# Two look-ups fewer, eight gathers more, and a transposition one step earlier in a cross-network tower

## The chip, the cores and the metric

The kernel runs on one core of one Trainium2 chip. A core has TensorE (PE in the profile; its weight loads, PEld, stand apart), VectorE (DVE), ScalarE (ACT), GpSimd (POOL) and SyncE (SP), which run their own instruction rows and wait for each other by semaphores. The metric is the device time in microseconds.

## The reference

For 512 examples, one row of 16 numbers is looked up in each of 39 tables. The 39 x 16 array `e` of an example goes through two layers of a cross network, their sums over the 16 numbers join 16 dense features, and three dense layers give one number.

```python
e = jnp.stack([tbl_0[ids[:, 0]], ..., tbl_38[ids[:, 38]]], axis=1)      # 512 x 39 x 16
x0, xk, outs = e, e, []
for W in (W0, W1):                                                       # Hn = 128 each
    xk = jnp.einsum('bid,bjd,ijh->bhd', x0, xk, W.reshape(39, Hk, Hn))
    outs.append(xk)
z = jnp.sum(jnp.concatenate(outs, axis=1), axis=-1)                      # 512 x 256
h = jnp.maximum(jnp.concatenate([z, dense_ctx], 1) @ W_top1 + b_top1, 0.0)
h = jnp.maximum(h @ W_top2 + b_top2, 0.0)
y = h @ W_top3
```

Of the tables 14 have 12,500 or 125,000 rows, 25 have 1,000 or 1,250.

## The kernel before

The examples stand in 4 chunks of 128, a chunk in 4 blocks of 32; `k` counts the 16 blocks, `n` the 112 tiles, seven to a block (`t` is the tile in its block, `j` the block in its chunk, `c` the chunk).

**Head.** The rows of the large tables are fetched by GpSimd, one indirect DMA for a field and a chunk (L463), chunk after chunk in one row, with no wait but the first. For chunk 0 the 25 small tables are read whole by plain DMAs and looked up on TensorE: VectorE makes one-hot matrices of the ids (L805), and TensorE multiplies them with the tables (L720), in three sets of 8, 8 and 9 fields, of 40, 40 and 36 matmuls. Sets 0, 1 and 2 go into pair_bank, into g_bank and turn_bank, and into x_bank and g_bank. After a set ScalarE copies what was found (L1143) and VectorE picks the even or the odd row (L822).

**Later chunks.** `PARTS` says how many groups of four small fields of each chunk are looked up on TensorE in the same way (`look_up_later`, L572, 20 matmuls a group). The fields beyond `LATER * PARTS[c]` are gathered (`first_gathered`, L325). For such a look-up the ids must be spread over partitions before, by `spread_later` (L582) at the tiles in `LATE_AT`, one transpose for each field, eight in the head for each of two groups. `look_step` (L329) sets the tile of each look-up: chunk c's stand in the blocks of chunk c - 1, at tile 4, and from the second block on where `PARTS[c]` is under 3 and c over 1. VectorE makes the one-hots (L862), ScalarE and VectorE take the result (L1152, L831).

**Blocks.** For each tile TensorE selects pair sums into pair_bank (`select_pair`, L493), ScalarE squares them (L1032, L1029), ScalarE or VectorE rounds them (L1037, L870), VectorE takes the rest (L882), and TensorE multiplies both parts with the weights (`layer1`, L521 to L524), four tiles behind the selection. When a block's seven tiles are summed, ScalarE copies the sum to x1h (L1052, at tile 3 of the next block), TensorE transposes it in four pieces (`turn_x1`, L535), ScalarE copies that to x_t (L1058, at tile 5), and `contract_d` (L555) uses it. Here `u` is the tile that layer1 has come to, so u = 0 is tile 4 and u = 1 tile 5. The second cross layer (`layer2`, L592) of a chunk runs within the blocks 2 and 3 of the next one.

**Change of chunks.** In the last block of a chunk the next chunk's numbers are split into three bf16 parts: ScalarE the first (L1015) and the second (L1021), VectorE the rest (L782) and the third (L788), for the fields 0 to 32 and 32 to 39 (`CUTS`). `SPLIT_AT[c]` holds for each of the two pieces the tile of the first step and the tile of the second. Then TensorE turns the parts (`turn`, L483), for which it also waits for x_t, and the copies of it (L1010, L854) free the next chunk.

All engine rows are written out by hand in the order in which the step functions issue them; there is no scheduler.

Of the kernel before, what the change touches and what calls it, by code (L numbers as in the profile page):

```python
# [33 lines left out]
NT = -(-PAIRS // 128)  # L34
# [10 lines left out]

CUTS = (0, 32, 39)

SPLIT_AT = ((), ((1, 4), (5, 5)), ((0, 1), (3, 4)), ((0, 1), (3, 4)))

TURNS = ((0, 5), (5, 11), (11, 16))  # L50

# [27 lines left out]
E = 3 * 16  # L79
NS = 25  # L80

PARTS = (0, 3, 3, 3)
LATE_AT = (NT + 1, 2 * NT + 3, 2 * NT + 5)
IDS_HELD = 24
LOOK_AT = 4
SLOTS = LATER * sum(PARTS)
HEAD_SLOTS = 16
# [6 lines left out]
def build_tower(nc, ids, tables, pair_w_a, pair_w_b, touches, select, w1, w_top1, w_dense, w_top2, b_top2, w_top3,  # L94
                dense_t, ident_b, ident_f, own_row, ident_h, row_ids, small_tables, y):
    with ExitStack() as ctx:
        def sb(name, shape, dt=F32):
            return ctx.enter_context(nc.sbuf_tensor(name, shape, dt))
# [20 lines left out]
        later_hot = sb("later_hot", [SP, HOT, LATER, CH], BF16)  # L119
        later_low = sb("later_low", [128, LATER * max(PARTS) * D], I32)  # L120
        wt1 = sb("wt1", [128, 2, F1])
# [11 lines left out]

        later_looked = rest[:, 0:LATER * max(PARTS) * E].rearrange("b (f q d) -> b f q d", q=3, d=D)
        parts = sb("parts", [128, D, 3, M], BF16)
# [123 lines left out]
        def wait(eng, s, value):  # L259

            if value > 0:
                eng.wait_ge(s, value)
# [18 lines left out]
        def wait_whole(eng, c, f1):  # L281

            if c == 0 or PARTS[c]:
                eng.wait_ge(words_done, lookups(c) if c or f1 == M else sum(f + w <= f1 for f, w, _ in SETS))
# [32 lines left out]
        def nth(c, part):  # L317

            return sum(PARTS[:c]) + part

# [4 lines left out]
        def first_gathered(c):  # L325

            return LATER * PARTS[c] if c else NS

        def look_step(c, part):  # L329


            return ((c - 1) * NB + part + (c > 1 and PARTS[c] < 3)) * NT + LOOK_AT
# [12 lines left out]
        def later_cols(f):  # L345

            return g_bank[f // 2][:, f % 2 * 2 * E:(f % 2 + 1) * 2 * E]
# [5 lines left out]
        def turned_x1(k):  # L353

            return x1_banks[0 if k == K - 1 else k % 2]

        def lookups(c):

            return len(SETS) + sum(parts > 0 for parts in PARTS[:c + 1])
# [109 lines left out]
        def _(pe):  # L469
# [57 lines left out]
            def turn_x1(k):  # L527
                pe.wait_ge(x1_kept, k + 1)
                if k == K - 1:
                    pe.wait_ge(g_dve, 2 * k)  # L530
                for g in range(NG):
                    if k == K - 1 and g == NG // 2:

                        pe.wait_ge(x1_kept, K + 1)
                    mm = pe.transpose(turned_x1(k)[:, g * H:(g + 1) * H], x1h[:, g * 128:(g + 1) * 128], idf[:, :])  # L535
                mm.then_inc(x1_turned, 1)
# [22 lines left out]
            def look_up_later(c, part):  # L559


                pe.wait_ge(picked, len(SETS) + nth(c, part))
                pe.wait_ge(dense_dve, 2)
                k = look_step(c, part) // NT
                kept = 2 * (k - 1)
                wait(pe, g_act, kept)
                wait(pe, g_dve, kept)
                for r in range(HOT):
                    pe.wait_ge(later_hot_done, HOT * nth(c, part) + r + 1)
                    for f in range(LATER):  # L570
                        rows = tab_parts[part // 2][:, LATER * (part % 2) + f, 2 * r:2 * r + 2, :, :]
                        mm = pe.matmul(later_cols(f), later_hot[:, r, f, :],  # L572
                                       rows.rearrange("p r q d -> p (r q d)"), start=(r == 0 and f % 2 == 0),
                                       stop=(r == HOT - 1 and f % 2 == 1))
                    mm.then_inc(later_row, 1)
# [68 lines left out]
            def step(n):  # L644


                c, j, t = n // (NT * NB), n // NT % NB, n % NT
                m = n - LAG1
                k, u = divmod(m, NT)
                late = 1 <= c < NCH and j == 0  # L650
                if late and t == 0:
                    layer1(m)
                    layer1(m + 1)
                if n < TILES:
                    select_pair(n)
                if u == 1 and k >= 1:
                    turn_x1(k - 1)
                if m >= 0 and (not late or t >= LAG1):
                    layer1(m)
                if late and t in (1, 2):  # L660
                    layer1(m + 1)
                if c + 1 < NCH and j == NB - 1 and t == NT - 1:
                    pe.wait_ge(x1_done, n // NT)
                    turn(c + 1, 0)
                    pe.wait_ge(xblk_done, n // NT + 1)
                    turn(c + 1, 1)
                    pe.wait_ge(sq_done, n)
                    turn(c + 1, 2)
                if t == XT_AT and n < TILES:
                    turn_x(n // NT)  # L670
                for part in look_at(n):
                    look_up_later(*part)
                if u == G_AT and k >= 1:
                    contract_d(k - 1, 0)
                    contract_d(k - 1, 1)
                if n >= TILES:
                    return
                if n in LATE_AT:

                    pe.wait_ge(dense_act, 2)  # L680
                    pe.wait_ge(later_ids_ok, HEAD_SLOTS // 8 + LATE_AT.index(n))
                    spread_later(HEAD_SLOTS // 8 + LATE_AT.index(n), turn_bank)
                if j == 2 and c >= 1:
                    layer2(c - 1, 3 * t, 3 * t + 3)
                if j == 3 and c >= 1 and t < 6:
                    layer2(c - 1, 21 + 3 * t, 24 + 3 * t)
                if j == 0 and c >= 2 and t == 2:
                    mlp1(c - 2)
                if j == 0 and c >= 2 and t == 6:
                    mlp2(c - 2)  # L690
                if j == 1 and c >= 2 and t == 3:
                    mlp3(c - 2)
# [83 lines left out]
        def _(dve):  # L776
# [143 lines left out]
            def step(n):  # L920
# [23 lines left out]
                for p in range(len(CUTS) - 1):  # L944
                    if splits and t == SPLIT_AT[c + 1][p][0]:
                        split_rest(c + 1, CUTS[p], CUTS[p + 1])
                    if splits and t == SPLIT_AT[c + 1][p][1]:
                        split_lo(c + 1, CUTS[p], CUTS[p + 1])
# [58 lines left out]
        def _(act):  # L1007
# [81 lines left out]
            def step(n):  # L1089
# [21 lines left out]
                if t == 4 and j == 1 and c >= 2:  # L1111
                    keep_y(c - 2)
                if n - 1 in LATE_AT:
                    keep_later_ids(HEAD_SLOTS // 8 + LATE_AT.index(n - 1), turn_bank)
                for p in range(len(CUTS) - 1):
                    if splits and t == SPLIT_AT[c + 1][p][0]:
                        split_first(c + 1, CUTS[p], CUTS[p + 1])
                    if splits and t == SPLIT_AT[c + 1][p][1]:
                        split_second(c + 1, CUTS[p], CUTS[p + 1])
# [144 lines left out]
```

## Time and profile before

| | before |
|---|---|
| median of 3 runs | 350.75 us (350.05 to 351.68) |
| the profiled execution | 351.68 us |
| its span | 349.9 us |
| TensorE busy | 226.4 us, 65% |
| VectorE busy | 163.4 us, 47% |
| ScalarE busy | 159.6 us, 46% |
| GpSimd busy | 90.7 us, 26% |

The profile shows one execution, and its span is what lies between its first and its last instruction. A row of a view names the line of the kernel, the engine, the operation and its tiles without buffer numbers; in brackets stands the idle time of the engine before it and what ended it. "Issue" is idle time that nothing in the profile explains.

### The profile page before, as it was taken

How to read it: one execution, taken by the hardware profiler on the slowest of the kernel's cores; microseconds unless marked ns; L12 is line 12 of the kernel's file. 1: busy time of each engine (PE TensorE's matmuls, PEld its weight loads, DVE VectorE, ACT ScalarE, POOL GpSimd, SP SyncE). 2: the span in 40 equal slices, each digit the busy share in tenths (PEclk: the TensorE clock that was granted, in tenths of full speed). 3: DMA queues.
4: the chain of work that ended last, by engine and by line, in shares of the span. 5: the costliest groups of instructions: out<-in, count | busy, mean ns of one | idle time of the engine just before them, and what ended most of it. 6: DMA issues, size and time to landing. Idle time of an engine off the chain costs nothing.

```text
span 349.9 us, 4818 instructions
## 1 busy us (share of the span) xinstructions
PE 226.4 (65%) x1717; PEld 176.1 (50%) x1717; DVE 163.4 (47%) x347; ACT 159.6 (46%) x319; POOL 90.7 (26%) x99
## 2 busy tenths in 40 slices
PE   5311110000010005989979999999999999999997
PEld 5200000000000004656756688888788877888796
DVE  4350000000000101888788987778967667666311
ACT  4700000000000201688997866867857777666311
POOL 5777777777777700000000000000000000000000
PEclk9999999999999999999999999999999999999999
DMA  6900000000000000019100000000000000000000
GB/s 175 270 13 7 8 8 7 7 7 7 7 7 7 7 1 0 1 48 303 39 27 3 3 0 2 0 3 1 2 2 0 3 0 3 0 2 0 2 0 2
DMA packets 7579, 8.57 MB, mean 24 GB/s; under 512 B 2631, under 2 KB 5164, under 8 KB 7556
## 3 DMA queue, kind: packets, MB, share of 16 engines
q1 hardware_dynamic: 4516, 7.48, 7.6%
q0 software_dynamic: 3040, 0.78, 2.9%
q8 instruction: 14, 0.23, 0.3%
q14 instruction: 9, 0.07, 0.1%
HBM read 8.25 MB, written 0.00 MB: 24 GB/s over the span
## 4 chain that ended last, share of the span: by engine, by line
PE 57%; issue 35%; DVE 4%; ACT 3%; DMA 1%; ACTq 0%; DVEq 0%
PE turn_bank L592 10%; PE x_bank L521 6%; PE pair_bank L493 6%; PE x_bank L524 5%; PE x_bank L523 5%; PE g_bank L555 3%; PE misc_bank L555 2%; PE g_bank L572 2%; PE turn_bank L630 2%; PE g_bank L720 2%; PE x_bank L535 2%; PE pair_bank L720 2%; PE turn_bank L603 2%; PE turn_bank L720 1%; PE x_bank L729 1%
## 5 line engine op out<-in xcount | busy, mean ns | idle before, releaser
L463 POOL DMA_INDIRECT emb<-tbl,ids_sb x95 | 90.5, 953 | 31.1 <-issue 28.6
L1032 ACT ACTIVATE prod<-pair_bank 128x512 f32<-128x512 f32 (+1 forms) x108 | 65.0, 609 | 38.8 <-PE pair_bank L493 37.4
L882 DVE TENSOR_TENSOR prod_lo<-prod,prod_hi 128x512 fp32r<-128x512 f32 x92 | 62.0, 688 | 10.2 <-ACT prod_hi L1037 9.4
L521 PE MATMUL x_bank<-prod_hi,pair_w_hi 128*128 128x512 f32 (+1 forms) x108 | 59.8, 554 | 1.2 <-DVE prod_lo L882 0.9
L1143 ACT ACTIVATE looked<-pair_bank 128x192 f32<-128x192 f32 x2 | 0.6, 328 | 105.0 <-remote 105.0
L822 DVE COPY_PREDICATED looked<-odd,pair_bank 128x192 f32<-128x192 int32 x2 | 0.6, 368 | 95.6 <-issue 95.6
L493 PE MATMUL pair_bank<-x,sel 117*128 117x512 bf16 (+1 forms) x112 | 42.0, 384 | 1.2 <-ACT x L1010 0.7
L592 PE MATMUL turn_bank<-g_sb,w_sb 128*128 128x128 f32 x312 | 42.3, 278 | 0.0
L592 PEld LDWEIGHTS turn_bank<-g_sb,w_sb 128*128 128x128 f32 x312 | 40.0, 191 | 3.4 <-issue 1.0
L1037 ACT ACTIVATE prod_hi<-prod 128x512 fp32r<-128x512 f32 x64 | 41.0, 641 | 0.2
L720 PE MATMUL g_bank<-tab_parts,onehot 125*128 125x96 bf16 x36 | 6.8, 257 | 46.4 <-issue 46.4
L524 PE MATMUL x_bank<-prod_hi,pair_w_lo 128*128 128x512 f32 x92 | 36.5, 397 | 0.0
L523 PE MATMUL x_bank<-prod_lo,pair_w_hi 128*128 128x512 f32 x92 | 36.3, 395 | 0.0
L720 PE MATMUL turn_bank<-tab_parts,onehot 125*128 125x96 bf16 x20 | 4.8, 239 | 44.9 <-issue 44.9
L720 PEld LDWEIGHTS g_bank<-tab_parts,onehot 125*128 125x128 bf16 x36 | 3.6, 121 | 49.7 <-issue 49.7
L870 DVE CAST prod_hi<-prod 128x512 fp32r<-128x512 f32 x44 | 18.7, 424 | 18.1 <-ACT prod L1032 18.0
L720 PEld LDWEIGHTS turn_bank<-tab_parts,onehot 125*128 125x128 bf16 x20 | 2.1, 103 | 47.6 <-issue 47.6
L521 PEld LDWEIGHTS x_bank<-prod_hi,pair_w_hi 128*128 128x128 f32 (+1 forms) x108 | 20.8, 193 | 6.2 <-DVE prod_lo L882 2.6
L720 PE MATMUL pair_bank<-tab_parts,onehot 125*128 125x96 bf16 x40 | 5.6, 265 | 22.1 <-issue 22.1
L524 PEld LDWEIGHTS x_bank<-prod_hi,pair_w_lo 128*128 128x128 f32 x92 | 17.3, 188 | 4.1
L523 PEld LDWEIGHTS x_bank<-prod_lo,pair_w_hi 128*128 128x128 f32 x92 | 17.5, 191 | 2.1 <-issue 0.2
L493 PEld LDWEIGHTS pair_bank<-x,sel 117*128 117x128 bf16 (+1 forms) x112 | 11.1, 102 | 12.2 <-issue 8.5
(147 smaller groups left out, 378.4 us busy)
## 6 DMA issues: line engine op xcount, KB each, us to landing
emb<-tbl,ids_sb POOLq DMA_INDIRECT x95
tab<-small SPq DMA_DIRECT2D x2, 560.0 KB
wt<-w_top SPq DMA_DIRECT2D x2, 512.0 KB, 4.6
tab<-small SPq DMA_DIRECT2D x1, 504.0 KB
wa<-pair_w_a SPq DMA_DIRECT2D x1, 448.0 KB
wb<-pair_w_b SPq DMA_DIRECT2D x1, 448.0 KB
wtd<-w_dense SPq DMA_DIRECT2D x1, 256.0 KB
dense_sb<-dense_t SPq DMA_DIRECT2D x1, 256.0 KB
```

The source lines that it names most:

```text
L463: pool.indirect_dma_start(out=emb[:, at:at + D], out_offset=None, in_=tables[f], in_offset=bass.IndirectOffsetOnAxis(ap=ids_sb[:, c * M + ...
L493: pe.matmul(pair_bank[n % 2][0:ROWS[t], :], sel[:, t, 0:ROWS[t]], block_rows(k), start=True, stop=True).then_inc(pair_sel, 1)
L521: mm = pe.matmul(x1_banks[k % 2][:, :], pair_w_hi[p, t, :], hi(n), start=(t == 0), stop=(t == FULL))
L523: pe.matmul(x1_banks[k % 2][:, :], pair_w_hi[p, t, :], lo(n), start=False, stop=False)
L524: mm = pe.matmul(x1_banks[k % 2][:, :], pair_w_lo[p, t, :], hi(n), start=False, stop=False)
L555: mm = pe.matmul(g_out(k, pair, half)[:, at * QC:(at + 1) * QC], x1_t[rows, g * H:(g + 1) * H], xblk[rows, k % XBUFS, g, :, :].rearrange(" ...
L592: mm = pe.matmul(turn_bank[:, 0:CH], w1_sb[:, i, :], g_sb[:, c % 2, i, :], start=(i == 0), stop=(i == M - 1))
L720: mm = pe.matmul(bank[:, f * 2 * E:(f + 1) * 2 * E], onehot[n][:, r, first + f, :], rows.rearrange("p r q d -> p (r q d)"), start=(r == 0 ...
L870: dve.tensor_copy(hi(n), prod[0:ROWS[t], n % RING, :]).then_inc(hi_dve, 1)
L882: dve.tensor_tensor(lo(n), prod[rows, n % RING, :], prod_hi[rows, n % RING2, :], ALU.subtract).then_inc(lo_done, 1)
L1032: act.activation(prod[0:ROWS[t], n % RING, :], pair_bank[n % 2][0:ROWS[t], :], ACT.Square).then_inc(sq_done, 1)
L1037: act.activation(hi(n), prod[0:ROWS[n % NT], n % RING, :], ACT.Copy).then_inc(hi_act, 1)
```

## The change

There are three edits. `PARTS` for the chunks 2 and 3 goes from three groups to two, and the third entry of `LATE_AT` goes with it. `turn_x1` is issued at the end of the step u = 0, no longer in step u = 1 after the selection. `SPLIT_AT` for chunk 1 puts the second step of the large piece at tile 2, where it was at tile 4, and both steps of the small piece at tile 6, where they were at tile 5.

```diff
-SPLIT_AT = ((), ((1, 4), (5, 5)), ((0, 1), (3, 4)), ((0, 1), (3, 4)))
+SPLIT_AT = ((), ((1, 2), (6, 6)), ((0, 1), (3, 4)), ((0, 1), (3, 4)))
...
-PARTS = (0, 3, 3, 3)
-LATE_AT = (NT + 1, 2 * NT + 3, 2 * NT + 5)
+PARTS = (0, 3, 2, 2)
+LATE_AT = (NT + 1, 2 * NT + 3)
...
                 if n < TILES:
                     select_pair(n)
-                if u == 1 and k >= 1:
-                    turn_x1(k - 1)
                 if m >= 0 and (not late or t >= LAG1):
                     layer1(m)
...
                 for part in look_at(n):
                     look_up_later(*part)
+                if u == 0 and k >= 1:
+                    turn_x1(k - 1)
                 if u == G_AT and k >= 1:
```

GpSimd's whole row, the difference of after against before:

```order
 L1201 MEMSET const-uint8-127 128x1
 L457 UNCONDITIONAL_BRANCH
-L463 DMA emb<-tbl,ids_sb 128x16 x95
+L463 DMA emb<-tbl,ids_sb 128x16 x103
 L96 UNCONDITIONAL_BRANCH
```

The eight new gathers are the fields 8 to 11 of the chunks 2 and 3, each at the head of its chunk's gathers.

TensorE in block 4, tiles 4 and 5, before (L502 transposes x for the block, L572 is a look-up for chunk 2):

```order
L502 MATMUL misc_bank<-sel,x 128x39 x4
L572 MATMUL g_bank<-tab_parts,later_hot 128x96 x20
L493 MATMUL pair_bank<-x,sel 128x512
L535 MATMUL x_bank<-idf,x1h 128x128 x4
L521 MATMUL x_bank<-prod_hi,pair_w_hi 128x512
```

and after:

```order
L502 MATMUL misc_bank<-sel,x 128x39 x4
L535 MATMUL x_bank<-idf,x1h 128x128 x4
L493 MATMUL pair_bank<-x,sel 128x512
L521 MATMUL x_bank<-prod_hi,pair_w_hi 128x512
L523 MATMUL x_bank<-prod_lo,pair_w_hi 128x512
```

The look-up is gone and the transposes of x1h stand ahead of the selection of tile 5; the same holds in block 8, and in the other blocks the transposes alone move.

ScalarE in block 3, tiles 2 to 6, before:

```order
L1062 ACTIVATE g_sb<-misc_bank 128x40x2x4
L1029 ACTIVATE emb<-pair_bank 128x512
L1052 ACTIVATE x1h<-x_bank 128x512
L1037 ACTIVATE prod_hi<-prod 128x512
L1032 ACTIVATE prod<-pair_bank 128x512
L1021 ACTIVATE parts<-rest 128x16x32
L1032 ACTIVATE prod<-pair_bank 128x512
L1037 ACTIVATE prod_hi<-prod 128x512
L1058 ACTIVATE x_t<-x_bank 128x512
L1015 ACTIVATE parts<-emb 128x16x7
L1021 ACTIVATE parts<-rest 128x16x7
L1032 ACTIVATE prod<-pair_bank 96x512
```

and after:

```order
L1062 ACTIVATE g_sb<-misc_bank 128x40x2x4
L1021 ACTIVATE parts<-rest 128x16x32
L1029 ACTIVATE emb<-pair_bank 128x512
L1052 ACTIVATE x1h<-x_bank 128x512
L1037 ACTIVATE prod_hi<-prod 128x512
L1032 ACTIVATE prod<-pair_bank 128x512 x2
L1037 ACTIVATE prod_hi<-prod 128x512
L1058 ACTIVATE x_t<-x_bank 128x512
L1032 ACTIVATE prod<-pair_bank 96x512
L1015 ACTIVATE parts<-emb 128x16x7
L1021 ACTIVATE parts<-rest 128x16x7
```

The second part of the large piece stands ahead of the square of tile 3 and of x1h, and the small piece behind the square of tile 6. VectorE's steps of the split (L788, and L782 of the small piece) move in the same way.

## Rows read from the trace of the kernel before

**Rows 1.** The page's 40 slices: busy tenths of an engine.

```profile
PE   5311110000010005989979999999999999999997
...
POOL 5777777777777700000000000000000000000000
```

**Rows 2.** Stages of the head: us, then busy us and instructions of each engine.

```profile
14.00:41.76 27.76, 4.09 (x18) 1.59 (x16) 6.12 (x13) 1.07 (x1) 21.08 (x22) 1.00 0.18 39
41.76:122.07 80.31, 6.67 (x28) 2.97 (x29) 1.22 (x4) 2.01 (x4) 60.80 (x65) 1.00 0.09 7
122.07:136.15 14.08, 1.91 (x9) 0.83 (x9) 0.00 (x0) 0.75 (x1) 0.01 (x1) 1.00 0.01 1
136.15:139.30 3.15, 3.15 (x38) 3.01 (x38) 1.65 (x5) 0.55 (x2) 0.00 (x0) 1.00 0.00 0
```

**Rows 3.** TensorE in order of time: start us, us, instruction, idle before.

```profile
11.78 2.24 PE L720 MATMUL pair_bank<-tab_parts,onehot 125*128 125x96 bf16 x26 [3.88 <-issue]
...
118.64 0.24 PE L720 MATMUL turn_bank<-tab_parts,onehot 125*128 125x96 bf16 x1 [2.56 <-issue]
...
136.14 0.24 PE L720 MATMUL turn_bank<-tab_parts,onehot 125*128 125x96 bf16 x1 [1.16 <-issue]
136.19 0.60 PE L720 MATMUL x_bank<-tab_parts,onehot 125*128 125x96 bf16 x5
```

**Rows 4.** The line L720: durations in ns, first and last start us.

```profile
L720 PE MATMUL pair_bank<-tab_parts,onehot x40: 236/281/281, 11.8 to 35.3; 125*128 125x96 bf16 x40
```

**Rows 5.** ScalarE in order of time, its first instruction after set 0.

```profile
120.06 0.55 ACT L1143 ACTIVATE looked<-pair_bank 128x192 f32<-128x192 f32 x2 [104.99 <-remote]
```

**Rows 6.** The line L463, and GpSimd's last instruction in order of time.

```profile
L463 POOL DMA_INDIRECT emb<-tbl,ids_sb x95: 940/944/1397, 2.9 to 121.1; - x95
...
121.13 0.95 POOL L463 DMA_INDIRECT emb<-tbl,ids_sb  x1 [0.30 <-issue]
```

**Rows 7.** Stages of the blocks, columns PE, PEld, DVE, ACT, POOL.

```profile
175.00:187.00 12.00, 10.14 (x72) 6.68 (x70) 10.39 (x23) 10.61 (x21) 0.00 (x0) 1.00 0.07 19
...
246.00:258.00 12.00, 12.00 (x96) 9.35 (x96) 9.86 (x23) 8.70 (x21) 0.00 (x0) 1.00 0.01 1
```

**Rows 8.** In order of time: spreading of ids in block 1, and block 4.

```profile
167.44 0.62 PE L582 MATMUL turn_bank<-eye_h,half_h 128*125 128x128 f16 x8
167.90 0.38 PE L493 MATMUL pair_bank<-x,sel 117*128 117x512 bf16 x1
...
189.77 0.63 ACT L1052 ACTIVATE x1h<-x_bank 128x512 f32<-128x512 f32 x1
189.86 1.01 PE L572 MATMUL g_bank<-tab_parts,later_hot 125*128 125x96 bf16 x20
...
190.71 0.38 PE L493 MATMUL pair_bank<-x,sel 117*128 117x512 bf16 x1
...
190.93 0.27 PE L535 MATMUL x_bank<-idf,x1h 128*128 128x128 f32 x1
```

**Rows 9.** In order of time, block 8 and block 12, tiles 3 to 5.

```profile
236.38 0.59 ACT L1052 ACTIVATE x1h<-x_bank 128x512 f32<-128x512 f32 x1
...
236.72 1.01 PE L572 MATMUL g_bank<-tab_parts,later_hot 125*128 125x96 bf16 x20
...
284.84 0.59 ACT L1052 ACTIVATE x1h<-x_bank 128x512 f32<-128x512 f32 x1
...
285.19 0.38 PE L493 MATMUL pair_bank<-x,sel 117*128 117x512 bf16 x1
...
285.49 0.66 PE L535 MATMUL x_bank<-idf,x1h 128*128 128x128 f32 x4
```

**Rows 10.** In order of time, the end of block 3.

```profile
179.22 1.20 ACT L1021 ACTIVATE parts<-rest 128x512 bf16<-128x512 bf16 x1
...
180.59 0.40 PE L524 MATMUL x_bank<-prod_hi,pair_w_lo 128*128 128x512 f32 x1
...
182.66 0.35 PEld L483 LDWEIGHTS x_bank<-idb,parts 128*117 128x117 bf16 x5 [2.10 <-ACT x_t L1058]
```

## The prediction

> **What bounds the kernel now.** I read the 40 slices of the page first, then a table of the head by stages, then the head in order of time on TensorE, ScalarE and GpSimd, and last the places in the blocks that the edits touch. The slices say where to look: TensorE is nearly idle from slice 6 to slice 14, and GpSimd is busy in the same slices and in no later one [rows 1]. The kernel therefore has two parts with different limits.
>
> The second part, from about 147 us on, is the sixteen blocks. TensorE is busy in all 12 us of a stage taken from its middle, VectorE 9.9 and ScalarE 8.7 [rows 7]. There an instruction taken from TensorE shortens the kernel and one taken from the others does not. Only near the change of chunks, as in the stage from 175 to 187 us, does TensorE wait, 1.9 us in 12 [rows 7].
>
> The first part is the head, and its long stretch is odd. TensorE runs the one-hot look-ups at L720. The first 26 matmuls take 2.24 us together; then the pace falls, to one matmul each 2.8 us, and at 136.19 it is back at once, with a group of five that takes 0.60 us together [rows 3]. Between 41.76 and 122.07 VectorE and ScalarE do almost nothing and GpSimd issues its gathers [rows 2]. Data don't explain it: the tables and one-hots are there, and the profile names no releaser. One more sign is that the last of the 40 matmuls of table set 0 starts at 35.3 by its record [rows 4], while ScalarE, which waits for exactly that matmul's semaphore, is released at 120.06 after 104.99 us [rows 5]. So what TensorE finishes is also told late. The gathers are 95, the first at 2.9 and the last at 121.13 with 0.95 us, to 122.07 [rows 6], so one each (121.13 - 2.9) / 94 = 1.26 us. The slow stretch begins while they run and ends, at 136.15, 14.1 us after the last of them. After 122 us no engine but TensorE has more than 0.75 us of work until it ends [rows 2]. In the 200 us after that, without gathers, nothing like it is seen.
>
> **Part one: eight more gathers.** By the look-up counts, fields 8 to 11 of chunks 2 and 3 are now gathered: 2 x 4 = 8 more DMAs at the end of GpSimd's row. They cost 8 x 1.26 = 10.1 us of GpSimd, which then ends at 132.1 instead of 122.07. Their data hide anyway: chunk 2 is split in block 7, well behind block 4, which is at 190 us [rows 8]. What decides is whether the slow stretch of TensorE ends with the gathers or by itself. I take it that it ends with them, 14 us behind, as now: they are the only other work in the stretch, it starts and ends near theirs, and while they run TensorE does 28 matmuls in 80.31 us (2.9 each), but 9 in 14.08 us (1.6 each) after them [rows 2]. Then TensorE gets free at 146.2. In the extra 10.1 us it does some 4 pairs, which it need not do in the fast stretch; there 38 matmuls take 3.15 us [rows 2], so 4 are worth 0.3 us. Head: **+9.8 us**. Bounds: if each gather holds TensorE for as long as the whole stretch lasts per gather, (136.15 - 2.9) / 95 = 1.40 us, it is 11.2 us; if the 14.1 us of trail shrink since less is left to do, about 8.
>
> The Trainium skill (SBUF — State Buffer, section "SBUF: two separate sides") speaks against this: it says that the ports of the engines and those of the DMAs are disjoint, so that a DMA and a compute operation can't slow each other. By that rule more gathers could not hold TensorE, and the time would be that of the rival "by itself" below. The trace does not fit the rule easily, since it shows TensorE slow beside nothing but gathers, yet 14 us without any gather are slow too, so it doesn't refute it.
>
> **Part two: two look-ups and eight transposes less on TensorE.** The twenty matmuls of a look-up (L572) take from 189.86 to the next instruction at 190.71, 0.85 us; two of the nine go, in blocks 4 and 8: -1.7 us. Of the transposes at L582, 20 become 12, since the fields to be spread fall from 36 to 28. Eight take 167.44 to 167.90 [rows 8]: -0.46 us. All of this stands in TensorE's full row. What goes with it on VectorE (ten one-hots, two picks) and ScalarE (two copies, 1024 columns of ids) lies beside TensorE and counts nothing.
>
> **Part three: turn_x1 one selection earlier.** It is no work more or less, but it now waits for ScalarE's copy x1h at a point where a selection used to be between, 0.22 us by the block at 190.71 to 190.93 [rows 8]. In block 4 TensorE comes to that point at 189.86, with the look-up gone, and the copy ends at 189.77 + 0.63 = 190.40 [rows 8]: a wait of 0.54. In block 8 it comes at 236.72 and the copy ends at 236.38 + 0.59 = 236.97 [rows 9]: 0.25. In block 12 it comes at 285.19, the copy ends at 285.43, and the transposes began at 285.49 already [rows 9], so only the selection that covered the wait is lost, 0.2. In the other blocks the copy is done in time; behind the four transposes the next selection comes later, and with it ScalarE's square, but ScalarE waits for selections anyway. Sum: **+1.0 us**. The gain, x_t ready 0.2 us sooner, has no taker that I see.
>
> **Part four: the split times of chunk 1.** ScalarE's second part of the split (L1021, 1.20 us at 179.22) moves from tile 4 to tile 2 of block 3, ahead of x1h, and the small pieces from tile 5 to tile 6, behind a square. TensorE waits at this boundary from about 180.99, the end of the matmul that starts at 180.59, to 182.66 [rows 10], for x_t and then for the last small piece. Queued behind the moved L1021 are the square of tile 3, x1h and so turn_x1; behind the late small pieces is the turning of chunk 1. The trace doesn't show the new order. At worst both L1021's 1.2 us less the slack there, about 0.9, comes on top; at best, since 1.2 us of work has left the row just ahead of the last piece, 0.5 is won. I take **+0.4 us**, nearer to the first, since two things are moved towards a wait and one away.
>
> **Sum.** Blocks: -1.7 - 0.46 + 1.0 + 0.4 = **-0.8 us** (ends: -2.7, if no wait comes, and +0.3). With the head: 9.8 - 0.8 = +9.0. The profiled execution, of 351.68 us (its span is 349.9), would take 360.7; against the median of the runs, 350.75, this gives **359.7 us**. This case's own range is 357.5 to 362.3.
>
> **Rivals.** *By itself.* The slow stretch depends on TensorE's own instructions: it ends exactly where table set 2 begins [rows 3], a point that the change does not move. For it: that boundary, and that the pace is no better at 14 to 41.76 us (18 matmuls in 27.76 us, 1.5 each) than without gathers [rows 2]. Against it: the start and end so near to the gathers'. Then only the blocks count: 350.75 - 0.8 = 350.0, no change.
>
> *Half.* The stretch ends after the same instruction, but it is only as slow as 2.9 us for each matmul while gathers run. Of the 9 matmuls after 122 us [rows 2], the first 10.1 us would then do 3.5 instead of 6.3 or so; the missing 2.8 at 1.6 us each are +4.5: 354.5.
>
> *Faster.* This is the other side, one mechanism: TensorE's full row sheds 2.2 us in the blocks, and the head stays. It decides when the waits of x1h and the boundary cost less than 0.4 us together; ScalarE, which has fewer ids and look-ups to copy, must then be early in blocks 4 and 8. With the boundary's 0.5 won besides it is 350.75 - 2.7 = 348.1, else about 348.6.
>
> **How the numbers follow.** Ended with the gathers 0.58; half 0.12; by itself with no change 0.20; faster 0.10. What a measurement of this kernel can tell from no change is about 0.5%, 1.8 us. So slower is 0.58 + 0.12 = 0.70, the same 0.20, faster 0.10. The prediction is the time of the likeliest. For 8 in 10 the range must take in the case of no change from its lower side, 349.0; above it ends at 362.5. That leaves out the faster case and the upper tail of the first. Its width comes from the head alone: the two readings of the slow stretch lie 10 us apart.
>
> **What would show it.** In the changed kernel's profile: GpSimd's last gather near 131; the first quick group of set 2 (L720 into x_bank) at 146 if the first case holds, at 136 if the head is by itself, near 141 if half. From that point to the end the span should be some 0.8 us shorter than now (349.9 - 136.2 = 213.7), with a wait at L535 before turn_x1 of about 0.5 us in block 4 and 0.25 in block 8. The prediction is wrong if the quick group stands at 136 with 103 gathers in the row.

## The result, and the profile after

| | before | after |
|---|---|---|
| median | 350.46 us (4 runs: 350.05 to 351.68) | 361.23 us (4 runs: 360.88 to 361.94) |
| ratio | | 1.031, 95% interval 1.029 to 1.033 |
| the profiled execution, its span | 351.68, 349.9 us | 362.48, 360.6 us |
| TensorE, VectorE, ScalarE, GpSimd busy | 226.4, 163.4, 159.6, 90.7 us | 224.8, 160.4, 158.7, 98.4 us |

The changed kernel is 10.8 us slower, with less work on three of four engines. The page's 40 slices of the kernel after (they are 9.0 us wide, those of [rows 1] 8.7):

```profile
PE   4311100000001010789997999999999999999997
...
POOL 5777777777777750000000000000000000000000
```

GpSimd is busy in 15 slices, and TensorE stays nearly idle until one slice later, as before (14, and one later). The line of the gathers (durations in ns, smallest, median and largest; then first and last start, us), and two stages of the head, the second from the end of the last gather on (columns: us, then busy us and instructions of PE, PEld, DVE, ACT and POOL, clock, DMA share, GB/s):

```profile
L463 POOL DMA_INDIRECT emb<-tbl,ids_sb x103: 940/944/1395, 2.9 to 131.2; - x103
```

```profile
41.76:122.07 80.31, 6.70 (x28) 3.04 (x29) 0.42 (x2) 1.07 (x3) 60.81 (x65) 0.50 0.08 7
132.17:147.59 15.42, 2.21 (x10) 0.87 (x10) 0.00 (x0) 0.00 (x0) 0.01 (x1) 0.50 0.01 1
```

From 41.76 to 122.07 the new kernel does the same 28 matmuls as the old one [rows 2]; the stretch only goes on longer. (The clock column has 0.50 here and 1.00 in [rows 2]. The 1.00 is not a measurement: the trace of the kernel before holds no granted clock ahead of 141.8 us, and most other executions of that kernel have a mean of 0.81 to 0.82, as most of the changed one have 0.80. A single matmul of L720 takes 0.24 us in both traces [rows 3] and the 28 take the same 6.7 us, so a difference in clock isn't what makes the stretch longer.) Most of the second stage passes without any transfer (the same columns, the DMA share being 0.00), and TensorE is slow there too:

```profile
133.40:147.50 14.10, 2.21 (x9) 0.76 (x8) 0.00 (x0) 0.00 (x0) 0.00 (x0) 0.50 0.00 0
```

TensorE in order of time, where it gets free, against [rows 3]:

```profile
144.09 0.24 PE L720 MATMUL turn_bank<-tab_parts,onehot 125*128 125x96 bf16 x1 [2.56 <-issue]
144.79 0.26 PE L720 MATMUL x_bank<-tab_parts,onehot 125*128 125x96 bf16 x1 [0.46 <-issue]
...
147.59 0.26 PE L720 MATMUL x_bank<-tab_parts,onehot 125*128 125x96 bf16 x1 [0.46 <-issue]
147.65 0.52 PE L720 MATMUL g_bank<-tab_parts,onehot 125*128 125x96 bf16 x4
147.97 0.60 PE L720 MATMUL x_bank<-tab_parts,onehot 125*128 125x96 bf16 x5
...
150.26 1.07 PE L729 MATMUL x_bank<-wa,touch 128*39 128x128 f32 x4
```

The old kernel became quick exactly where table set 2 begins (L720 into x_bank). Here five matmuls of set 2 are still slow, one each 0.70 us, and the pace returns inside the set. So the boundary was a coincidence. ScalarE's first instruction behind set 0, against [rows 5], has moved by 0.94 us only:

```profile
121.00 0.55 ACT L1143 ACTIVATE looked<-pair_bank 128x192 f32<-128x192 f32 x2 [105.86 <-remote]
```

The quick pace begins at 147.6 where it began at 136.15: **+11.4 us**. L729, the next step, starts at 150.26, which was 139.19: +11.07. From block 13 to the end of the span the shift is +10.77 (10.78 at the last instruction). So the blocks won 11.07 - 10.77 = 0.3 us. Following ScalarE's copy x1h (L1052), which stands once in each block, shows where:

| place | before | after | shift | change |
|---|---|---|---|---|
| L729, end of the head | 139.19 | 150.26 | +11.07 | |
| x1h in block 2 | 168.09 | 179.16 | +11.07 | 0 |
| L1015, large piece, block 3 | 175.15 | 185.47 | +10.32 | -0.75 |
| x1h in block 3 | 177.74 | 189.37 | +11.63 | +1.31 |
| first turning of block 3's end (L483) | 182.69 | 194.33 | +11.64 | 0 |
| x1h in block 4 | 189.77 | 201.41 | +11.64 | 0 |
| x1h in block 5 | 198.75 | 210.07 | +11.32 | -0.32 |
| x1h in block 8 | 236.38 | 247.60 | +11.22 | -0.10 |
| x1h in block 9 | 246.91 | 257.76 | +10.85 | -0.37 |
| x1h in block 12 | 284.84 | 295.60 | +10.76 | -0.09 |
| x1h in block 13, then to the end | 295.02 | 305.79 | +10.77 | 0 |

The blocks 4 and 8 in order of time, against [rows 8, 9] (weight loads of L535 are PEld):

```profile
201.41 0.63 ACT L1052 ACTIVATE x1h<-x_bank 128x512 f32<-128x512 f32 x1
202.09 0.42 PEld L535 LDWEIGHTS x_bank<-idf,x1h 128*128 128x128 f32 x4 [0.53 <-ACT x1h L1052]
...
247.60 0.59 ACT L1052 ACTIVATE x1h<-x_bank 128x512 f32<-128x512 f32 x1
248.24 0.42 PEld L535 LDWEIGHTS x_bank<-idf,x1h 128*128 128x128 f32 x4 [0.25 <-ACT x1h L1052]
```

And the end of block 3, against [rows 10], ScalarE and TensorE:

```profile
187.89 1.13 ACT L1021 ACTIVATE parts<-rest 128x512 bf16<-128x512 bf16 x1
188.90 0.61 ACT L1029 ACTIVATE emb<-pair_bank 128x512 f32<-128x512 f32 x1
189.37 0.62 ACT L1052 ACTIVATE x1h<-x_bank 128x512 f32<-128x512 f32 x1
...
190.04 0.66 PE L535 MATMUL x_bank<-idf,x1h 128*128 128x128 f32 x4 [0.73 <-ACT x1h L1052]
...
191.97 0.59 ACT L1058 ACTIVATE x_t<-x_bank 128x512 f32<-128x512 f32 x1
192.45 0.59 ACT L1032 ACTIVATE prod<-pair_bank 96x512 f32<-96x512 f32 x1
192.92 0.40 ACT L1015 ACTIVATE parts<-emb 128x112 bf16<-128x112 bf16 x1
193.71 0.41 ACT L1021 ACTIVATE parts<-rest 128x112 bf16<-128x112 bf16 x1 [0.38 <-DVE rest L782]
...
194.33 0.46 PE L483 MATMUL x_bank<-idb,parts 128*117 128x128 bf16 x5 [1.79 <-ACT parts L1021]
```

In the old kernel ScalarE's row has no gap from 172.7 to 183.5 us: near this boundary ScalarE is the bound, and not TensorE. The whole loss has arisen by x1h, behind the moved L1021. What follows cancels out. From x1h to x_t pass 2.60 us instead of 3.45, as L1021 no longer stands between them. From x_t to the turning pass 2.36 us instead of 1.50: the turning waits for the last small piece, as it did before, and now the square of tile 6 and 0.38 us of waiting for VectorE stand ahead of that piece.

### The profile page after: what moved, and what is told of

Same layout as the page of the kernel before. It is cut to its first block, busy times and chain, and to the rows that moved or that the text cites. A ratio compares the mean times of both kernels' runs of the same rounds, so it can differ in the third digit from the quotient of the medians.

```text
span 360.6 us, 4693 instructions
## 1 busy us (share of the span) xinstructions
PE 224.8 (62%) x1669; PEld 174.2 (48%) x1669; DVE 160.4 (44%) x333; ACT 158.7 (44%) x314; POOL 98.4 (27%) x107
## 4 chain that ended last, share of the span: by engine, by line
PE 55%; issue 34%; DVE 6%; another core or an unknown queue 2%; ACT 2%; DMA 1%; DVEq 0%; ACTq 0%
PE turn_bank L592 10%; PE x_bank L521 6%; PE pair_bank L493 6%; PE x_bank L524 5%; PE x_bank L523 5%; PE g_bank L555 3%; PE misc_bank L555 2%; DVE onehot L805 2%; PE x_bank L535 2%; PE turn_bank L630 2%; PE g_bank L720 2%; PE g_bank L572 2%; PE turn_bank L603 2%; PE turn_bank L720 1%
## 5 line engine op out<-in xcount | busy, mean ns | idle before, releaser
L463 POOL DMA_INDIRECT emb<-tbl,ids_sb x103 | 98.1, 953 | 33.6 <-issue 31.1
L1032 ACT ACTIVATE prod<-pair_bank 128x512 f32<-128x512 f32 (+1 forms) x108 | 63.5, 599 | 38.6 <-PE pair_bank L493 38.6
L521 PE MATMUL x_bank<-prod_hi,pair_w_hi 128*128 128x512 f32 (+1 forms) x108 | 61.5, 570 | 1.1 <-DVE prod_lo L882 0.7
L720 PE MATMUL g_bank<-tab_parts,onehot 125*128 125x96 bf16 x36 | 6.9, 258 | 49.1 <-issue 49.1
L720 PE MATMUL turn_bank<-tab_parts,onehot 125*128 125x96 bf16 x20 | 4.8, 239 | 51.2 <-issue 51.2
L720 PEld LDWEIGHTS g_bank<-tab_parts,onehot 125*128 125x128 bf16 x36 | 3.6, 121 | 51.8 <-issue 51.8
L720 PEld LDWEIGHTS turn_bank<-tab_parts,onehot 125*128 125x128 bf16 x20 | 2.1, 105 | 53.9 <-issue 53.9
L720 PE MATMUL pair_bank<-tab_parts,onehot 125*128 125x96 bf16 x40 | 5.4, 266 | 21.9 <-issue 21.9
L493 PEld LDWEIGHTS pair_bank<-x,sel 117*128 117x128 bf16 (+1 forms) x112 | 11.1, 102 | 12.3 <-issue 8.5
```

Of the source, the lines that this page charges most:

```text
L463: pool.indirect_dma_start(out=emb[:, at:at + D], out_offset=None, in_=tables[f], in_offset=bass.IndirectOffsetOnAxis(ap=ids_sb[:, c * M + ...
L493: pe.matmul(pair_bank[n % 2][0:ROWS[t], :], sel[:, t, 0:ROWS[t]], block_rows(k), start=True, stop=True).then_inc(pair_sel, 1)
L521: mm = pe.matmul(x1_banks[k % 2][:, :], pair_w_hi[p, t, :], hi(n), start=(t == 0), stop=(t == FULL))
L720: mm = pe.matmul(bank[:, f * 2 * E:(f + 1) * 2 * E], onehot[n][:, r, first + f, :], rows.rearrange("p r q d -> p (r q d)"), start=(r == 0 ...
L1032: act.activation(prod[0:ROWS[t], n % RING, :], pair_bank[n % 2][0:ROWS[t], :], ACT.Square).then_inc(sq_done, 1)
```

## The experiments

The theory was that the slow stretch of the head ends with the gathers, the rivals that it ends by itself or half with them. "The kernel before" had a median of 350.2 us beside the first four kernels, 350.55 beside the others.

**One part alone: the look-ups, then the order.**

```diff
-PARTS = (0, 3, 3, 3)
-LATE_AT = (NT + 1, 2 * NT + 3, 2 * NT + 5)
+PARTS = (0, 3, 2, 2)
+LATE_AT = (NT + 1, 2 * NT + 3)
```

> The kernel before with the look-up edit alone: two groups of fields of the chunks 2 and 3 gathered instead of looked up, 103 gathers, turn_x1 and the split times as before. If the loss comes from the gathers in the head, this has it whole: the quick group of table set 2 starts near 147.6 as in the changed kernel (136.19 before), and the time is 350.5 + 11.4 - 1.8 = 360.1 us, or a little more where the removed look-ups leave a wait. If the loss came from the moved transposes or the split times, it is at 349.

Measured: 360.83 us, ratio 1.031 (1.029 to 1.032): the whole change. The last of 103 gathers starts at 131.67, and the quick pace begins at 147.54:

```profile
147.54 0.40 PE L720 MATMUL g_bank<-tab_parts,onehot 125*128 125x96 bf16 x3 [0.46 <-issue]
```

L729 follows at 148.59. From there to the start of the last instruction (356.17) are 207.6 us, where the kernel before has 348.30 - 139.19 = 209.1: the blocks win 1.5 us, of the 2.2 forecast for it.

The other half is turn_x1 at the end of step u = 0 and the new `SPLIT_AT`, with the old `PARTS`:

> The kernel before with the other two edits, turn_x1 one selection earlier and the new split times of chunk 1, and its 95 gathers. By the prediction's terms for a kernel that keeps its look-ups (the wait in block 12 of 0.2 us, the boundary 0.4 us; blocks 4 and 8 keep their cover) 350.5 + 0.6 = 351.1 us, with the quick group of set 2 at 136.2 as before. If these edits pay by an earlier x_t and a freer ScalarE, it is under 350.0.

Measured: 351.69 us, ratio 1.0035 (1.0022 to 1.0049), so +1.2 us, where +0.6 was expected. The quick pace begins as expected, but in the middle of table set 2:

```profile
136.32 0.25 PE L720 MATMUL x_bank<-tab_parts,onehot 125*128 125x96 bf16 x1 [0.45 <-issue]
```

In its trace 348.02 - 137.55 = 210.5 us lie between L729 and the last instruction, +1.4. The edits of order give back nearly all that the two look-ups save. The two were not run apart, but the traces show where each acts. The table has the time since L729 less the same time in the kernel before:

| place | e1, look-ups alone | e2, order alone | the whole change |
|---|---|---|---|
| x1h in block 1 | -0.33 | +0.39 | -0.01 |
| x1h in block 2 | -0.31 | +0.41 | 0 |
| L1015, large piece, block 3 | -1.08 | +0.41 | -0.75 |
| x1h in block 3 | -0.77 | +1.42 | +0.56 |
| x1h in block 4 | -0.84 | +1.50 | +0.57 |
| x1h in block 5 | -1.18 | +1.50 | +0.25 |
| x1h in block 9 | -1.53 | +1.43 | -0.22 |
| x1h in block 13 | -1.53 | +1.35 | -0.30 |
| the last instruction | -1.53 | +1.36 | -0.29 |

The first row lies ahead of everything that the edits touch in the blocks, so its -0.33 and +0.39 are not theirs; what they are isn't shown. Past it e2 loses 1.0 us, all between L1015 and x1h of block 3, where L1021 was moved ahead of x1h. In all other blocks the earlier turn_x1 costs nothing that can be seen. And e1, with turn_x1 in its old place, waits for x1h in the blocks 4 and 8 too:

```profile
199.01 0.42 PEld L535 LDWEIGHTS x_bank<-idf,x1h 128*128 128x128 f32 x4 [0.40 <-ACT x1h L1052]
245.26 0.42 PEld L535 LDWEIGHTS x_bank<-idf,x1h 128*128 128x128 f32 x4 [0.23 <-ACT x1h L1052]
```

**Are the gathers the cause?** First the gathers of the chunks 1 to 3 behind the head:

```diff
             for c in range(NCH):
+                if c == 1:
+                    pool.wait_ge(looked_up, len(SETS))
                 for f in range(first_gathered(c), M):
```

> The kernel before; GpSimd waits after the 14 gathers of chunk 0 until the look-ups of all three table sets are done, and only then issues the 81 others. If the gathers hold TensorE, the head's look-ups are quick: set 2 is done before 30 us, and a slow stretch of about 81 x 1.40 = 113 us appears beside the blocks instead, so the time stays within some per cent of 350. If TensorE's own instructions make the slow stretch, the quick group of set 2 stays near 136, and with the gathers behind it chunk 1 comes late: 350 to 360. If the gathers slow only the look-ups (L720) and not the blocks, the time falls to about 350 - 110 = 240.

Measured: 338.51 us, ratio 0.967 (0.964 to 0.970). Its slices:

```profile
PE   5359363100000002399989999999999999999997
...
POOL 5744777777777773000000000000000000000000
```

The head is over by 28.5 us (at L731, the L729 of the kernel before). The stretch isn't gone: it has moved with the gathers, to block 0. The 81 gathers begin at 28.8, and 28.8 + 81 x 1.40 = 142.2; TensorE selects the seven tiles of block 0 by 56 us, the eighth only at 131.21, and from 143.2 to 147 it is never idle for more than 0.2 us:

```profile
131.21 0.61 PE L495 MATMUL pair_bank<-x,sel 117*128 117x512 bf16 x1 [68.68 <-ACT prod L1034]
```

The instructions of TensorE there are mostly others (selections, layer1), so the stretch does not belong to the look-ups of the head. With chunk 0's 14 gathers alone ahead, the slow pace of L720 (L722 here) ends here:

```profile
22.07 0.40 PE L722 MATMUL g_bank<-tab_parts,onehot 125*128 125x96 bf16 x3 [0.43 <-issue]
22.78 0.50 PE L722 MATMUL turn_bank<-tab_parts,onehot 125*128 125x96 bf16 x4 [0.31 <-issue]
23.08 0.52 PE L722 MATMUL g_bank<-tab_parts,onehot 125*128 125x96 bf16 x4
```

Then the 27 gathers of chunk 3 left out (chunk 3's gathered numbers are set to zero, and nothing waits for them):

```diff
-            for c in range(NCH):
+            for c in range(NCH - 1):
                 for f in range(first_gathered(c), M):
```

> The kernel before without the 27 gathers of chunk 3 (those fields are set to zero by VectorE and nobody waits for them; the output of the last chunk is wrong by this). If each gather holds TensorE for 1.40 us, the quick group starts near 2.9 + 68 x 1.40 = 98.1, where TensorE may have fewer instructions behind it, and the time is 350.5 - 38 = 312 us, plus what is left to catch up in set 1, up to 2 us. If the trail is constant it is at 121.13 - 27 x 1.26 + 15 = 102. If TensorE's own instructions set the end, it stays at 136 or, where the pace without gathers is 0.7 us an instruction, falls to some 115 to 120.

Measured: 313.1 us, ratio 0.894 (0.892 to 0.895), 37.1 us for 27 gathers, 1.37 each. The quick pace begins here, behind a last gather that ends at 88.6:

```profile
97.72 0.24 PE L720 MATMUL g_bank<-tab_parts,onehot 125*128 125x96 bf16 x1 [1.83 <-issue]
98.44 0.41 PE L720 MATMUL g_bank<-tab_parts,onehot 125*128 125x96 bf16 x3 [0.48 <-issue]
98.66 0.52 PE L720 MATMUL turn_bank<-tab_parts,onehot 125*128 125x96 bf16 x4
```

The trail is 9.8 us here, 14.1 before, 15.4 after. It grows with the number of gathers, and the end of the stretch is one price per gather:

| kernel | gathers | first gather | quick again | per gather |
|---|---|---|---|---|
| e3, the head | 14 | 2.9 | 22.8 | 1.42 us |
| e4 | 68 | 3.0 | 98.4 | 1.40 |
| before | 95 | 2.9 | 136.15 | 1.40 |
| e2 | 95 | 3.1 | 136.3 | 1.40 |
| e1 | 103 | 2.9 | 147.5 | 1.40 |
| after | 103 | 2.9 | 147.6 | 1.40 |

GpSimd starts one every 1.25 us (0.94 and 0.30 of idle, [rows 6]); the price is 1.40. So each gather would leave some 0.15 us behind, and these would pile up to the trail. That was the theory for the next runs.

**What of a gather costs?** The same 95 as plain DMAs of the rows 0 to 127, on GpSimd's queue:

```diff
-                    pool.indirect_dma_start(
-                        out=emb[:, at:at + D], out_offset=None, in_=tables[f],
-                        in_offset=bass.IndirectOffsetOnAxis(ap=ids_sb[:, c * M + f:c * M + f + 1], axis=0),
-                    ).then_inc(gathered[c][piece_of(c, f)], 16)
+                    pool.dma_start(emb[:, at:at + D], tables[f][0:128]).then_inc(gathered[c][piece_of(c, f)], 16)
```

> The kernel before, with each of the 95 indirect gathers replaced by a plain DMA on GpSimd's queue that reads the rows 0 to 127 of the same table into the same place: same count, same bytes, same queue, no list of row numbers. The looked-up numbers of these fields are therefore not the reference's. If the slow stretch of TensorE comes with every DMA that GpSimd starts, it stays: first quick group of table set 2 near 136 us, time 345 to 352 us. If it belongs to the indirect form alone, the head ends near 28.5 us, as in e3_gathers_behind, and nothing stalls later: about 350.2 - (136.2 - 28.5) = 242 us. In between (a smaller price per DMA), the quick group stands at 2.9 us plus 95 times that price.

Measured: 230.96 us, one run, where 242 was expected. Its slices and its line of DMAs:

```profile
PE   4489789999799999999999999999999999999996
...
POOL 5999999994000000000000000000000000000000
```

```profile
L463 POOL DMA_DIRECT2D emb<-tbl x95: 534/534/872, 2.9 to 53.4; - x95
```

No slow stretch at all; the look-ups of the head are over at 18.7 us. The queue moved the same 3040 packets and 0.78 MB as before. So it is neither the bytes, nor the packets, nor the queue, nor that GpSimd issues DMAs, but something that comes with the indirect form. That form differs in two more things: its rows lie scattered in the table, where the plain DMA reads 128 in a row, and GpSimd is busy with it for 0.94 us instead of 0.53. The next run speaks against the first, since half the scattered rows cost the same; the second was not tested apart.

Half of each gather's rows (the other 64 partitions are set to zero):

```diff
-                        out=emb[:, at:at + D], out_offset=None, in_=tables[f],
-                        in_offset=bass.IndirectOffsetOnAxis(ap=ids_sb[:, c * M + f:c * M + f + 1], axis=0),
+                        out=emb[0:64, at:at + D], out_offset=None, in_=tables[f],
+                        in_offset=bass.IndirectOffsetOnAxis(ap=ids_sb[0:64, c * M + f:c * M + f + 1], axis=0),
```

> The kernel before, with each of the 95 gathers cut to 64 of the 128 partitions (the other 64 rows are left at zero, so half of the looked-up numbers are missing). If the price of 1.40 us is one for a row gathered, it falls to about 0.70 us and the slow stretch ends near 2.9 + 95 x 0.70 = 69 us, or with GpSimd's own issue (95 x its new period) if that is later: time about 283 us. If it is one for a DMA, whatever its size, the stretch ends at 136 us and the time stays at 350 us.

Measured: 352.43 us, one run. The gathers are issued a little faster, the last at 117.5, and TensorE is quick again from 136.26, the same (136.26 - 2.9) / 95 = 1.40 us each:

```profile
134.18 0.24 PE L720 MATMUL turn_bank<-tab_parts,onehot 125*128 125x96 bf16 x1 [0.49 <-issue]
136.26 0.48 PE L720 MATMUL g_bank<-tab_parts,onehot 125*128 125x96 bf16 x4 [1.84 <-issue]
```

With half the rows and bytes the price is the same, so it is one per gather and not one per row. The queue moved 3040 packets here too, now of half the size, so a price per packet of the indirect form is not excluded.

**Gathers further apart.** Here is the test of the backlog. GpSimd writes a scratch tile behind each gather and waits for that:

```diff
+            s = 0
             for c in range(NCH):
                 for f in range(first_gathered(c), M):
...
                     ).then_inc(gathered[c][piece_of(c, f)], 16)
+                    for _ in range(1):
+                        s += 1
+                        pool.memset(scratch[:, :], 0.0).then_inc(spaced, 1)
+                        pool.wait_ge(spaced, s)
```

> The kernel before, with one memset of a 128x256 scratch tile on GpSimd behind each gather, and a wait for it, so that gathers start further apart than the 1.40 us each was found to cost (a period of about 1.6 us, estimated from the 1.26 us of now). Theory of a backlog (each gather takes 1.40 us behind GpSimd, they are started every 1.26 us, so work piles up by 0.14 us a gather, 14 us by the last, and TensorE is held while anything is piled up): with the longer period nothing piles up, TensorE gets through between two gathers and the head ends well before the last gather, below 80 us, the time falls by 50 us or more. Theory of presence (TensorE is held for as long as gathers are being issued at all, and 14 us more): gathers end near 152 us, the quick group stands at 160 to 166 us, the time is 375 to 382 us.

Measured: **245.7 us, ratio 0.700 (0.696 to 0.704)**, with more work than before: 95 memsets. Its slices, its gathers, and two of them in order of time:

```profile
PE   4488389999639998999999999999999999999996
...
POOL 4888888888888888888888888850000000000000
```

```profile
L466 POOL DMA_INDIRECT emb<-tbl,ids_sb x95: 949/952/1642, 3.0 to 160.9; - x95
```

```profile
20.72 0.95 POOL L466 DMA_INDIRECT emb<-tbl,ids_sb  x1 [0.27 <-issue]
21.67 0.33 POOL L472 MEMSET scratch<- 128x256 f32 x1
22.27 1.00 POOL L466 DMA_INDIRECT emb<-tbl,ids_sb  x1 [0.27 <-issue]
```

GpSimd gathers until 162 us, longer than in any kernel so far, and TensorE runs beside it at full pace. The look-ups of the head are over at 19.0 us. This version beats both kernels, the one before by 105 us.

With four memsets for one:

> As e6_spaced with four memsets behind each gather (a period of some 2.4 us, gathers until about 230 us). Backlog: the head ends below 60 us, and the time is set by the gathered rows of the chunks, last of all chunk 3 at about 230 us with its four blocks of 12 us and the rest behind it: about 290 to 300 us. Presence: TensorE is held until the last gather, the quick group stands past 230 us, the time is 440 us or more.

Measured: 344.91 us, ratio 0.983 (0.977 to 0.989), where 290 to 300 was expected. The look-ups of the head are over at 18.8 us, the gathers reach to 262.5 us, and the chunks wait for their rows (VectorE's first step of the split, L789, 81.9 us in 5 waits). The backlog theory held, its number did not: I had counted 2.4 us a gather and they were (262.5 - 2.9) / 94 = 2.76.

Was it the distance, or that GpSimd waited? The same memset without a wait, four scratch areas in turn:

```diff
+                    if s >= 4:
+                        pool.wait_ge(spaced, s - 3)
+                    pool.memset(scratch[:, s % 4, :], 0.0).then_inc(spaced, 1)
+                    s += 1
```

> As e6_spaced, with the same memset of 128x256 behind each gather, but four scratch areas in turn, and each memset waits only for the one four gathers back, long done. So GpSimd never waits, and the period of the gathers is longer by the memset's 0.33 to 0.36 us alone: 1.25 + 0.35 = 1.6 us. Backlog theory (what counts is that gathers are started no faster than one in 1.40 us): quick as e6_spaced, head ended by 25 us, time 243 to 250 us. Rival (what counted in e6_spaced is that GpSimd waited for its own memset, 0.27 us idle ahead of each gather, not the period): slow as before, the quick group of set 2 past 136 us and the time 350 us or more.

Then the wait with hardly any distance, the memset being 128x1, and one in the middle, of 128x128:

> As e6_spaced with a memset of 128x1 in place of 128x256: GpSimd still waits for it behind each gather, but the period is only 0.95 (gather) + 0.10 (memset) + 0.27 (idle ahead of a gather in e6_spaced) = 1.32 us, under 1.40. Backlog theory: slow nearly as before, the stretch ends at 2.9 + 95 x 1.40 = 136 us, now about 95 x 0.08 = 8 us behind the last gather instead of 14; time 350 us (if the mean period comes out near 1.40, the head may be quick in parts). Rival (the wait counts, not the period): quick, head ended by 25 us, time 240 us or under.

> As e6_spaced with a memset of 128x128: period 0.95 + 0.2 + 0.27 = 1.42 us at the least, just over 1.40. Both theories: quick head. The gathers end some 95 x 0.13 = 12 us sooner than in e6_spaced, and the waits for gathered rows there (10.2 us on VectorE, 7.3 on ScalarE) shrink: 235 to 243 us. If 1.42 is too near to what a gather takes and work piles up in places, the time is well over 245.7 us.

The gathers of e10, e9 and e11, in this order:

```profile
L466 POOL DMA_INDIRECT emb<-tbl,ids_sb x95: 942/942/1079, 3.0 to 132.9; - x95
```

```profile
L466 POOL DMA_INDIRECT emb<-tbl,ids_sb x95: 950/952/1497, 2.9 to 146.4; - x95
```

```profile
L466 POOL DMA_INDIRECT emb<-tbl,ids_sb x95: 949/952/1577, 2.8 to 148.9; - x95
```

| kernel | waits | closest starts | mean period | time |
|---|---|---|---|---|
| before | no | 1.24 us | 1.26 | 350.5 us |
| e10 | yes | 1.32 | 1.38 | 349.2 (one run) |
| e9 | no | 1.44 | 1.53 | 270.5 (one run) |
| e11 | yes | 1.44 | 1.55 | 254.1, 262.6, 263.5, 271.1 |
| e6 | yes | 1.54 | 1.68 | 245.7 |

In e10 TensorE comes further in its row while it is held, to L736 (the L729 of the kernel before), but it is still held until about 2.9 + 95 x 1.40 = 136 us:

```profile
135.57 0.37 PE L736 MATMUL x_bank<-wb,touch 96*39 96x128 f32 x1 [1.06 <-issue]
139.20 2.90 PE L613 MATMUL g_bank<-dense_sb,wtd 128*128 128x384 f32 x4 [3.26 <-issue]
```

The time follows the distance and not the wait. Under 1.40 us the wait helps nothing; over it the kernel without a wait is quick. The forecasts for e9 (243 to 250) and e11 (235 to 243) missed, though: 1.44 us apart is too near, TensorE still stands for up to 9.8 us in places (e9), and e11's runs scatter. So 1.40 us is a mean price, and it takes some room above it.

Last, the changed kernel with e6's spacing:

> The changed kernel, all three edits, with the spacing of e6_spaced. Without the slow stretch the eight added gathers no longer cost 1.40 us each of TensorE, but chunk 3's rows come 8 x 1.68 = 13 us later. If only the blocks count, it is level with e6_spaced or up to 2 us faster, 243.5 to 246 us, since two look-ups and eight transposes are gone. If the gathered rows set the end of the split of chunks 1 to 3, as the 10.2 us of waits for them in e6_spaced suggest, it is slower: chunk 2 by up to 4 x 1.68 = 7 us and chunk 3 by up to 13 us, so up to 259 us.

Measured: 254.3 us, ratio to before 0.726 (0.722 to 0.731), so 254.3 / 245.7 = 3.5% slower than e6. Its longest waits for gathered rows:

```profile
DVE rest L789 <- DMA emb<-tbl,ids_sb: 19.0, 4, 7.1
ACT parts L1022 <- DMA emb<-tbl,ids_sb: 16.0, 4, 5.3
```

(us in all, times, longest.) In e6 the same two lines have 10.2 and 7.3 us. Of the 8.6 us between the two some 1.2 may be the edits of order, by e2. So even with the slow stretch out of the way eight more gathers are a bad trade: now the blocks wait for the gathers themselves.

## Why the prediction was right, and where it was not

**The head, +9.8 us: mechanism right, size off.** The quick pace came back at 147.6, not 146.2; +11.4 at that point and +11.1 at L729. The step that failed is the one that took the trail of 14.1 us as fixed and counted 8 x 1.26. The trail grows by 0.15 us a gather; the upper bound of the same paragraph, 8 x 1.40 = 11.2, was the right reading, and e4, with 9.8 us of trail, shows it. How far TensorE has come in its row when it gets free differs between traces: with the quick pace at the same points, L729 stands 1.7 us earlier in e1 than in the changed kernel and 1.6 us earlier in e2 than in the kernel before. So the +11.07 at L729 is chance within that much, and the +11.4 is the figure to compare. That the stretch belongs to the gathers and not to a point in TensorE's row was argued before, from thin signs; e3 and e4 show it.

**By itself, half.** Both are refuted, by the slow matmuls of set 2 in the trace after and by e4. The boundary of table set 2, which stood for "by itself", was chance.

**Disjoint ports.** The trace after and e5 say what the prediction could not: 95 plain DMAs with the same bytes do TensorE no harm, as the Trainium skill (SBUF — State Buffer, section "SBUF: two separate sides") has it, and 95 indirect ones do. In the trail of 15.4 us the DMA share is 0.01, in its last 14 us 0.00, and TensorE is still held, so the hold isn't the transfer at a port. The rule can be true and still not bound what a gather costs TensorE.

**The blocks, -0.8 us: -0.3 by the traces, with its terms wrong.** The prediction put the two look-ups at -1.7 us and booked waits of 0.54 and 0.25 us to the earlier turn_x1. Both waits came, 0.53 in block 4 and 0.25 in block 8, and block 4's sum of look-up and wait is -0.32 (-0.31 forecast). But e1, with turn_x1 in its old place, waits 0.40 and 0.23 there and wins the same: 0.34 and 0.37 us. So the waits come from taking the look-ups out, two look-ups are worth 0.7 us and not 1.7, and the earlier turn_x1 costs nothing; the two errors cancel. Block 8 has -0.37, where -0.60 was expected: 0.14 of the rest is turn_x1 itself, from which to the next instruction pass 0.49 us instead of 0.35, and 0.11 is L630, 1.89 instead of 1.78; why isn't shown. Block 12 cost nothing, where 0.2 had been put. The transposes and ids taken out (-0.46 forecast) show in e1 as -0.77 up to the split in block 3 and as -0.46 by x1h of that block.

The other term that was mis-sized is the one on the split times: by e2 +1.0 us instead of +0.4, over its own bound of 0.9. I had weighed L1021's 1.2 us against a slack of TensorE, but there ScalarE's row is full, so what was moved ahead there cost x1h and, in block 3, a wait of 0.73 us at L535 that the forecast did not have. I had called the other blocks' copies "done in time"; in block 3 that was wrong because of this very edit. The late small pieces cost 0.86 us behind x_t, and L1021 gone from between x1h and x_t gives 0.85 back.

**The sum.** +11.07 - 0.30 = +10.77, of which +9.8 - 0.8 = +9.0 was forecast. The two errors, of the head and of the blocks, lie on the same side; within the blocks the terms of part two and part three erred by some 1 us each against one another, which is luck.

## What to carry to other kernels

When one engine crawls beside another that only issues DMAs, plot the end of the crawl against the number of those DMAs before pricing one more: two counts are enough to tell a price per DMA from a fixed trail. Indirect gathers issued back to back can cost TensorE, and every engine that waits for it, more than their transfers do; space them, or put other GpSimd work between them, and check that the rows still come before they are needed. A split or copy moved to an earlier tile is priced on the row of the engine that does it, which near a change of stage may not be the one that bounds the kernel.

## What was not expected of the hardware

- 95 indirect gathers of 128 rows started 1.25 us apart (e8: 1.21) held TensorE until 1.40 us each had passed (1.40 to 1.42 for 14, 68, 95 and 103 gathers, and for 64 rows instead of 128). Started at least 1.54 us apart they did not; at 1.44 us they did in part. What it is that takes the 1.40 us isn't shown.
- While it lasts, TensorE starts instructions at multiples of about 0.70 us (144.09, 144.79 and 147.59 above, the last four steps on), and what it finishes is told late: ScalarE waits 105.86 us, to 121.00, for matmuls of which the last starts at 34.2 by its record. In e3 this fell on block 0, and TensorE did nothing from 80 to 129 us while ScalarE's longest wait was this:

```profile
ACT rest L1154 <- remote: 70.4, 1, 70.4
```

- A third more time from gather to gather on GpSimd (1.68 us for 1.26), whose row then ended 40 us later (162 us instead of 122), made the kernel 30% faster.
